# Two attentions and two expert mixtures: four separate stages against one order of events

**Profile.** One profiled execution on the slowest core, in us unless ns is written; L12 is line 12 of the kernel. 1 busy time (PEld: TensorE's weight loads), 2 busy tenths in 40 slices (PEclk: granted clock), 3 DMA queues, 4 the chain that ended last, 5 costly groups with the idle time before them and its releaser, 6 DMA issues. The chain is left out here.

```text
span 2128.5 us, 31221 instructions
## 1 busy us (share of the span) xinstructions
PE 1461.7 (69%) x12328; PEld 866.2 (41%) x12328; DVE 971.5 (46%) x1850; ACT 672.9 (32%) x882; POOL 881.7 (41%) x836
## 2 busy tenths in 40 slices
PE   1477678578676413678888888788886846966771
PEld 1245555345343301344444444344444634544441
DVE  1443474522121134767666777666636625221220
ACT  0133233112111010455555555555562221211110
POOL 2000147258888851112122111121102763588887
PEclk9787689789888755799999999999995978988885
DMA  5211345224444431121111112211104532344443
GB/s 118 56 32 42 102 122 137 61 53 68 61 62 53 43 44 47 46 66 42 41 42 42 47 42 61 57 41 37 42 7 132 151 92 71 52 62 61 60 54 32
DMA packets 181863, 132.00 MB, mean 62 GB/s; under 512 B 16849, under 2 KB 173281, under 8 KB 181730
## 3 DMA queue, kind: packets, MB, share of 16 engines
q1 hardware_dynamic: 136674, 96.54, 16.9%
q0 software_dynamic: 45056, 33.59, 12.1%
HBM read 55.86 MB, written 41.94 MB: 46 GB/s over the span
## 5 line engine op out<-in xcount | busy, mean ns | idle before, releaser
L1541 DVE TENSOR_REDUCE b_mx<-b_ps 128x2 f32<-128x768 f32 (+3 forms) x352 | 391.1, 1124 | 197.8 <-PE b_ps L1331 195.1
L1238 ACT ACTIVATE b_pT<-b_ps 128x1024 f32<-128x1024 f32 x320 | 323.1, 1022 | 239.0 <-PE b_ps L1350 237.2
L617 PE MATMUL f_ps<-f_xgT,f_wexp 128*128 128x512 f32 x512 | 283.1, 704 | 159.2 <-DVE f_hT L782 137.8
L336 POOL DMA_INDIRECT f_xg<-xn,f_tokens x256 | 246.2, 962 | 140.8 <-issue 75.6
L617 PEld LDWEIGHTS f_ps<-f_xgT,f_wexp 128*128 128x128 f32 x512 | 110.8, 228 | 288.3 <-DVE f_hT L782 145.6
L365 POOL DMA_INDIRECT out<-f_eo,f_tokens x128 | 200.2, 1564 | 54.7 <-issue 37.8
L365 POOL DMA_INDIRECT x<-f_eo,f_tokens x128 | 199.3, 1557 | 54.4 <-issue 38.1
L1323 PE MATMUL b_ps<-b_kT,b_qT 62*128 62x128 bf16 (+3 forms) x1024 | 137.3, 318 | 122.4 <-DMA b_kT<-b_parts 81.1
L456 ACT ACTIVATE f_gel<-f_ps 128x512 f32<-128x512 f32 x128 | 76.5, 598 | 435.1 <-PE f_ps L617 417.5
L1296 PE MATMUL b_ps<-b_pT,b_v 128*32 128x512 f32 (+3 forms) x2048 | 198.1, 467 | 1.6 <-ACT b_pT L1238 1.5
L1115 POOL TENSOR_TENSOR b_rstd<-b_ve,b_expo 128x4 f32<-128x4 f32 x16 | 16.8, 1049 | 419.4 <-DVE b_ve L1517 419.4
(11 more groups left out here) (235 smaller groups left out, 2102.3 us busy)
## 6 DMA issues: line engine op xcount, KB each, us to landing
f_wexp<-w_exp SPq DMA_DIRECT2D x32, 384.0 KB
b_qT<-b_parts SPq DMA_DIRECT2D x96, 128.0 KB, 2.5
b_kT<-b_parts SPq DMA_DIRECT2D x96, 128.0 KB, 2.5
f_xr<-x SPq DMA_DIRECT2D x32, 256.0 KB
xn<-f_xn SPq DMA_DIRECT2D x32, 256.0 KB
f_xn_again<-xn SPq DMA_DIRECT2D x32, 256.0 KB
x<-f_y SPq DMA_DIRECT2D x16, 256.0 KB
f_xg<-xn,f_tokens POOLq DMA_INDIRECT x256
```

Of the source, the lines that this page charges most:

```text
L336: nc.gpsimd.indirect_dma_start(xg[:, e, k, :], None, written, indices(e, k))\
L617: last = nc.tensor.matmul(ps[:, 2 + 2 * (u % 2) + half_w, :], wexp[:, s, half_w * FE + j * P:half_w * FE + (j + 1) * P], xgT[:, s, a * 512 ...
L1238: last = nc.scalar.activation(pT[:, g % RING, :], here, ACT.Exp, scale=SCALE)
L1541: last = nc.vector.tensor_reduce(mx[:, t * H + h0:t * H + h0 + heads].rearrange("p (x a) -> p a x", a=2), here.rearrange("p (a x k) -> p a ...
```

**Timings so far.**

| | before |
|---|---|
| median of 3 runs | 2131.7 us (2126.57 to 2142.53) |
| the profiled execution, its own time | 2130.21 us |
| its span in the trace | 2128.5 us |
| PE (TensorE matmul) busy | 1461.7 us (69%) |
| DVE (VectorE) busy | 971.5 us (46%) |
| POOL (GpSimd) busy | 881.7 us (41%) |
| ACT (ScalarE) busy | 672.9 us (32%) |

**Computes.**

```python
x = attn_a_x                                   # (16, 512, 128) float32
x = x + attn_a(layernorm(x))
x = x + ffn(layernorm(x))
x = x + attn_b(layernorm(x))
x = x + ffn(layernorm(x))                      # the same weights again

# attn_a: every 4th token; 64 of them form a causal segment; 16 heads of 8; biases
# attn_b: all 512 tokens of a batch, causal; q and k rotated, a decay bias on the scores
def ffn(h):                                    # E = 16 experts, hidden width 256
    scores = softmax(einsum('bsd,ed->bse', h, gate_w)).transpose(0, 2, 1)
    w, idx = top_k(scores, 64)                 # each expert picks 64 tokens of each batch
    t = take_along_axis(h[:, None], idx[..., None], axis=2)
    a = gelu(einsum('becd,efd->becf', t, Wg)) * einsum('becd,efd->becf', t, Wu)
    eo = einsum('becf,edf->becd', a, Wd) * w[..., None]
    out = zeros.at[idx].add(eo)                # scattered back by token
    shared = einsum('bsf,df->bsd', gelu(h @ Ws_g.T) * (h @ Ws_u.T), Ws_d)
    return out + shared
```

**Patch.** The four blocks become one program with one list of events that all engines walk; no loops in registers are left. Every event that uses PSUM goes through the same ring of three slots. Routing runs by groups of 8 batches: groups 0 and 1 are the two halves of f1, groups 2 and 3 those of f2. An expert now works on 4 tiles of one group at a time, 64 expert steps in all, and loads its weights anew each time. Group 0 runs ahead of attention b. The 16 experts of group 1 are put into turns -3 to 3 of attention b, the shared expert of f2 for batch b into turn b + 2, and the 16 experts of group 2 into turns 11 to 16. The last shared batch, the routing of group 3 and its 16 experts come after attention b. The shared expert uses the turned rows that the router uses, so the rows are no longer loaded back and turned a second time.

```diff
-def pipeline(eng, body, count, peel, drain):
-def moe_block(nc, tag, src, dst, xn_dram, gate_w, w_exp, w_sh, wd_sh):
-        ps = ctx.enter_context(nc.psum_tensor(f"{tag}_ps", [P, 8, 512], F32))
-        xr = sb("xr", [P, B * T, D])
-        xn_again = sb("xn_again", [P, 2, T, D])
...
-def attention_block(nc, tag, src, dst, turns, w_qkv, w_o, causal_tiles, bias=None, gates=None, keep=None):
...
+GROUPS = (8, 8, 8, 8)
+STACKS, RING = 3, 6
+XM, XG, WEXP, XGT, EO = 3, 6, 3, 3, 3
+GATHER_LEAD = 6
...
+def weave(main, extra):
+    out, taken = [], 0
+    for n, event in enumerate(main):
+        out.append(event)
+        want = len(extra) * (n + 1) // len(main)
+        out += extra[taken:want]
+        taken = want
+    return out + extra[taken:]
+def load_rows(n):
+    return [(("mload", n), None)]
+def norm_rows(n):
+    return [(("mstats", n), None), (("maggr", n), None), (("mxn", n), None)]
+def turn_rows(n):
+    return [used("mxT", n, reader="act"), used("mlg", n, reader="act")]
+def shared_up(n):
+    return [used("mgu", n, j, reader="dve") for j in range(FJ)]
+def shared_down(n):
+    return [used("mdn", n, reader="dve")]
+def route(u):
+    return ([(("soft", u, c), None) for c in range(3)] + [used("rowsT", u, reader="dve")]
+            + [(("top", u, r), None) for r in range(ROUNDS)]
+            + [(("pick", u), None), used("tokT", u, reader="dve")])
+def gathers(first, last, group):
+    return [(("gather", x), None) for x in range(first, min(last, E * (group + 1)))]
+def expert_up(x):
+    return [used("egu", x, j, reader="dve") for j in range(FJ)]
+def expert_down(x):
+    return [used("edn", x, reader="dve")]
+def expert_out(x):
+    return [(("scatter", x), None)] + gathers(x + GATHER_LEAD, x + GATHER_LEAD + 1, x // E)
+def expert_in(x):
+    return [used("xgT", x, reader="act")]
+def weights(x):
+    return [(("ew", x), None)] if x < ROUTE.experts else []
+def shared_stream(first, last):
+    out = []
+    for n in range(first, last):
+        out += shared_up(n)
+        if n + 1 < last:
+            out += turn_rows(n + 1)
+        if n + 2 < last:
+            out += norm_rows(n + 2)
+        out += shared_down(n)
+        if n + 3 < last:
+            out += load_rows(n + 3)
+    return out
+def expert_stream(first, last):
+    out = []
+    for x in range(first, last):
+        up = expert_up(x)
+        out += [up[0]]
+        if x > first:
+            out += expert_down(x - 1) + expert_out(x - 1) + weights(x + 2)
+        out += [up[1]]
+        if x + 1 < last:
+            out += expert_in(x + 1)
+    return out + expert_down(last - 1) + expert_out(last - 1) + weights(last + 2)
...
+def turn_events(whole, i, up=(), early=(), late=()):
...
+    work = []
+    if m:
+        work += [used("v", jm, reader="act")]
+    if x:
+        work += [used("xnT", jx, reader="act")]
+        work += [used("qk", jx, c, reader="act") for c in range(form.qk)]
+    if f:
+        work.insert(min(1, len(work)), used("sums", jf, reader="dve"))
+    others = weave(list(up), work) if up else work
+    heads = maxima(form.max_half if up else 5)
+    out += weave(others, heads) if others else heads
+    begun = done
+    halves = ([], [])
...
+        halves[2 * g // NG].extend(here)
+    for main, extra in zip(halves, (early, late)):
+        out += weave(main, list(extra)) if main else list(extra)
+    return out
+def build_order():
+    out, weighted, entered = [], set(), set()
+    def ready(xs):
+        some = []
+        for x in xs:
+            if x not in weighted:
+                some += weights(x)
+                weighted.add(x)
+            if x not in entered:
+                some += expert_in(x)
+                entered.add(x)
+        return some
+    for i in range(-3, A_TURNS + 1):
+        late = []
+        if i == A_TURNS:
+            for n in range(3):
+                late += load_rows(n)
+            late += norm_rows(0) + norm_rows(1) + turn_rows(0)
+        out += turn_events(False, i, late=late)
+    shared = shared_stream(0, B)
+    eight = shared.index(turn_rows(7)[1]) + 1
+    twelve = shared.index(shared_down(12)[0]) + 1
+    out += shared[:eight] + route(0)[:3]
+    out += weave(shared[eight:twelve], route(0)[3:] + gathers(0, GATHER_LEAD, 0))
+    out += ready([0]) + weights(1) + weights(2)
+    experts = expert_stream(0, E)
+    five = experts.index(expert_down(4)[0]) + 1
+    out += weave(experts[:five], shared[twelve:])
+    out += weave(experts[five:], route(1) + gathers(E, E + GATHER_LEAD, 1))
+    weighted.update(range(0, E + 3))
+    entered.update(range(E))
+    plan = {i: ([], []) for i in range(-3, B + 2)}
+    todo = list(range(E, 2 * E))
+    for i, count in zip(range(-3, B), (3, 3, 3, 2, 2, 2, 1)):
+        plan[i][0].extend(todo[:count])
+        todo = todo[count:]
+    todo = list(range(2 * E, 3 * E))
+    for i, count in zip(range(11, B + 1), (3, 3, 3, 3, 2, 2)):
+        plan[i][0].extend(todo[:count])
+        todo = todo[count:]
+    for b in range(B):
+        plan[b + 2][1].append(B + b)
+    out += ready(plan[-3][0])
+    for i in range(-3, B + 1):
+        experts, rows = plan[i]
+        up, early, late = [], [], []
+        for n, x in enumerate(experts):
+            one = expert_up(x)
+            up += [one[0]] + (expert_down(experts[n - 1]) if n else []) + [one[1]]
+            early += expert_out(x)
+        for n in rows:
+            one = shared_up(n)
+            up += [one[0]] + (expert_down(experts[-1]) if experts else []) + [one[1]]
+            early = shared_down(n) + early
+        if experts and not rows:
+            up += expert_down(experts[-1])
+        if i == 9:
+            early += route(2)[:8]
+            late += route(2)[8:] + gathers(2 * E, 2 * E + GATHER_LEAD, 2)
+        late += ready(plan[i + 1][0])
+        if 1 <= i <= B:
+            n = B + i - 1
+            late += load_rows(n) + norm_rows(n) + turn_rows(n)
+        out += turn_events(True, i, up, early, late)
+    out += shared_up(2 * B - 1) + shared_down(2 * B - 1)
+    out += route(3) + gathers(3 * E, 3 * E + GATHER_LEAD, 3)
+    out += ready([3 * E]) + weights(3 * E + 1) + weights(3 * E + 2)
+    tail = expert_stream(3 * E, 4 * E)
+    out += tail
+    return out
...
+                elif kind == "gather":
+                    x, u = j, j // E
+                    first, n_rows = ROUTE.first[u], ROUTE.size[u]
+                    wait_read(pool, ("tokT", u))
+                    for s in range(2):
+                        pool.wait_ge(m_xn_stored[s], 16 * ((first + n_rows + 1 - s) // 2))
+                    if x >= XG:
+                        pool.wait_ge(psum_filled, order.filled(("xgT", x - XG)))
+                    source = xn_of[first // B].rearrange("b n d -> (b n) d")[0:(first % B + n_rows) * N, :]
+                    for k in range(ROUTE.tiles[u]):
+                        which = bass.IndirectOffsetOnAxis(ap=tokens[:, u % 2, x % E, k:k + 1], axis=0)
+                        nc.gpsimd.indirect_dma_start(xg[:, x % XG, k, :], None, source, which)\
+                            .then_inc(gathered[x % XG], 16)
+                elif kind == "scatter":
+                    x, u = j, j // E
+                    first, n_rows = ROUTE.first[u], ROUTE.size[u]
+                    wait_read(pool, ("edn", x))
+                    pool.wait_ge(m_y_stored, 16 * (first + n_rows))
+                    target = dst_of[u].rearrange("b n d -> (b n) d")[0:(first % B + n_rows) * N, :]
+                    for k in range(ROUTE.tiles[u]):
+                        need(pool, scattered[k], 16 * ROUTE.before(x, k))
+                        which = bass.IndirectOffsetOnAxis(ap=tokens[:, u % 2, x % E, k:k + 1], axis=0)
+                        nc.gpsimd.indirect_dma_start(target, which, eo[:, x % EO, k, :], None, compute_op=ALU.add)\
+                            .then_inc(scattered[k], 16)
...
+                if kind == "xload" and j > 0:
+                    sp.wait_ge(xn_ready, j)
+                    if j >= A_TURNS:
+                        n = j - A_TURNS
+                        sp.wait_ge(m_y_stored, 16 * (n + 1))
+                        wait_scattered(sp, E * (ROUTE.group_of[n] + 1))
+                    load_x(j)
...
```

More of the change, by code:

```diff
@@ L822, in __init__ @@
                 self.uses.append((reader, counts[reader]))
-    def has(self, key):
-        return key in self.use_of
+        self.gu_keys = [key for key, _ in events if key[0] in ("mgu", "egu")]
+        exps = [key for key, _ in events if key[0] == "exp"]
+        self.ring = {key: n % RING for n, key in enumerate(exps)}
+        self.ring_free = {}
+        for n, key in enumerate(exps):
+            if n >= RING:
+                _, j, g = exps[n - RING]
+                self.ring_free[key] = max(self.nth["pv", j, s, k] for s, k in form_of(j).pv_of_group(g)) + 1
     def slot(self, key):
@@ new lines, with __init__, tile_count, before @@
+class Routing:
+    def __init__(self):
```

(170 more changed lines are left out.)

1523 lines of the change are left out of this document (519 added, 1004 removed).

**Outcome.** New time over old: 1.056, so slower.

The changed kernel takes 2249.05 us (median of 10 runs, 2241.86 to 2259.86) against 2129.01 us (10 runs of the kernel before, 2121.24 to 2142.53). The ratio is 1.056, 95% interval 1.053 to 1.059. The forecast was 2000 us.

What follows compares the result with a forecast made beforehand. GpSimd was taken to bound the experts, TensorE attention b. 245 us attention a, then 165 and 175 reach 585; 120 filling and 1005 filled turns reach 1710; 95 and 175 reach 1980; PSUM loss makes 2000 us, between 1920 and 2100.

Steps and rivals of the forecast that it cites:

- GpSimd bounds the experts, TensorE attention b; the second halves of the mixtures and f2's shared expert can go where the other is idle: Experts: GpSimd busy 32.7 of 40 us; attention b: TensorE 34.6 of 40; half of each roughly 290 us GpSimd stretch stays exposed.
- 875 had been added up: TensorE work in attention b's filled turns: 590 us attention, 37 experts, 130 shared work, 118 group 2.
- Attention a is unchanged, to 245 us: First stage of the kernel: attention a still ends at 245 us, the start of the forecast sum.
- Group 0 is through at 585 us: f1's first half after attention a: shared work and first routing 165 us, group 0's experts about 175, reaching 585 us.
- Filling attention b takes 120 us, covered by 11 experts: Start of attention b, after group 0: its 120 us of filling is covered by 11 of group 1's experts.
- The filled turns run at a density of 0.87: Attention b's filled turns: 875 us of TensorE work at 0.87 density takes 1005 us, reaching 1710 us.
- Three shared slots of PSUM cost some 20 us: Whole program: some loss at three shared PSUM slots brings the sum from 1980 to 2000 us.
- The routing of group 2 in the turns: Attention b's turns: given no term of its own; the sum names only the first routing and group 3's.
- Draining, last routing and last experts 270 us: End of the kernel: draining, last shared batch and group 3's routing 95 us, last experts 175, reaching 1980 us.
- The way to the other side: Single in-order list: engines wait on the other stage; filled turns at 0.7 density, 1250 us; total about 2300 us; slower 0.09.
- the raw sum of 1980 us: Whole kernel: all stretches added up to the last experts, before the loss at PSUM slots that makes it 2000 us.

**Why the prediction was wrong.**

The forecast was 2000 us, 6% faster; the kernel was 5.6% slower (ratio 1.056, 1.053 to 1.059).

**The step that failed.** The prediction gave the filled turns of attention b the busy share that TensorE has in attention alone, 0.87, and let 11 experts vanish in the filling of attention b. The turns ran at 0.78 and took 1114 us instead of 1005, and the filling took 216 us instead of 120. These two terms are 205 of the 241 us between the forecast of 2000 us and the profiled span of 2241 us.

**The main cause.** All engines walk one list in order, and VectorE, which empties the slots of PSUM that TensorE fills, stood again and again at a short step of the other stage. Two such steps carry most of it. Rows were loaded right ahead of their use, behind attention's own DMAs: VectorE stood about 7 us in each of ten turns, and TensorE 5.7 to 8.5 us in nine of them; with this load alone issued earlier in the turn, 3.6% (76 us) went. And the 1 us power that makes 1 / sqrt(var + eps) stood on GpSimd behind gathers and adds of 0.95 and 1.57 us each: VectorE waited 161 us for it between 640 and 1960 us, up to 37.7 us at a time, against 3.3 us in the whole kernel before; with this power alone taken off GpSimd, 4.0% (85 us) went. That kernel has 1.5 - 0.5 var on VectorE instead, which is another function and one operation, so what an exact root there leaves of the 85 us is not shown. A third part is not of the turns: attention b's constants, now loaded at the start behind the edge rows and a big copy, held attention a up; loaded first, they gave back 1.3% (28 us, give or take 10). With all three the kernel took 2072.7 us against 2145.5 us, ratio 0.964: with the simpler formula, the order that had lost 5.6% gains 3.6%.

Taking the prediction's steps in turn:

- *GpSimd bounds the experts, TensorE attention b; the second halves of the mixtures and f2's shared expert can go where the other is idle.* Right about the bounds, and the amounts of work were right: TensorE was busy 868 us in the filled turns, 875 had been added up. (The 0.96 us a gather and the 70 us of the shared down product in that sum are on the page of the kernel before, 962 ns and 69.8 us, not among the rows that it names.) Wrong in what follows. With the turns left empty, the same program took 2172.5 us, 1.4% more than the kernel before and 4.3 points less than with the turns filled. As placed, the work cost more inside than outside. How the empty turns would do with the three edits was not run, so what filling gains over them once mended is not shown.
- *Attention a is unchanged, to 245 us.* Its last output is copied at 253 us, only 8 us late, though it began late: its first exponential at 140 us against 98. The setup of attention b now stands at the head of the lists; it was priced at nothing. With its constants loaded first the stage ended at 231 us, so 20 of the 28 us won back are time that the forecast had not counted on.
- *Group 0 is through at 585 us.* 628, 43 us late: 8 of them from attention a, and 375 instead of 340 us for f1's first half. None of the edits shortened that half (379 us with all three), and why it was priced too low stays open.
- *Filling attention b takes 120 us, covered by 11 experts.* 216 us. This is the term that missed most for its size. The experts did not hide in the filling, they held it up: three waits for the power, 38, 34 and 29 us, follow each other there. Without the power on GpSimd it took about 170 us, so 50 us of the miss stay; with all three edits GpSimd is busy 118 of the 165 us that the filling then takes. The Trainium skill, page "DMA: Bandwidth & Descriptors", section "SWDGE vs HWDGE vs iDMA", has it that accumulating DMAs can only be issued from GpSimd; in this trace all 256 adds are on POOL, and so it is the small operation that must leave that engine, not the adds.
- *The filled turns run at a density of 0.87.* This took the share of busy time of attention alone, from one stretch of 40 us, and held it for the mixed turns. Over all the turns of the kernel before it was 596 of 720 us, 0.83, and by that the same sum gives 1057 us. Measured 0.78, at a granted clock of 0.87 against 0.95, and 1114 us. A shared batch in a turn cost 18 us (65.0 against 47.1 us with nothing in it); with the three edits 8.6 us (55.7), which is about its TensorE time (8 us more busy than an empty turn). With the three edits all filled turns took 1016 us at 0.84. So the price of 1005 us was nearly right for a list without these waits, and the share was a result that such a list has to earn.
- *Three shared slots of PSUM cost some 20 us.* No run shows them as a cost of their own: with the same ring 197 us were won back.
- *The routing of group 2 in the turns* was not in the sum. Its turn took 107 us against 65; there the power stood behind 24 gathers and TensorE had a gap of 24 us. With all three edits it still took 111 us against 56, and a dense row of 24 gathers accounts for 31 to 36 us of that: with the row in the next turn, the two turns took 75 and 88 us instead of 111 and 57.
- *Draining, last routing and last experts 270 us.* 283, right.
- *The way to the other side*: engines standing at waits of the other stage, a density of 0.7, 2300 us, with a chance of 9%. This was the right mechanism at too high a price: the density was 0.78 and not 0.7, and half an expert did not cost 15 us (the last 16 took 178 us, 11 each). The order of the lists held the evidence: the load and its use side by side in one turn, and the power behind the adds in GpSimd's list. 12 adds of 1.56 us and 12 gathers of 0.96 us for three experts, 30 us without the pauses between them, price the wait before any run.

Brought to a kernel before of 2129 us, the kernel with the three edits takes 2052 us, 52 above the forecast and 72 above the raw sum of 1980 us. In its profile that rest lies in f1's first half (379 us, 340 forecast) and in the filling of attention b (165 us, 120 forecast), not in the filled turns (1016 us, 1005 forecast). What makes these two long was not taken apart.

**What to carry to other kernels.**

When two stages are put into one in-order list, go through each engine's list and ask of every short step whose result another engine needs: what stands ahead of it, and for how long? A 1 us step behind 24 indirect DMAs became a wait of 20 to 38 us here. Issue loads a good part of a turn ahead of their use, and keep small links of a chain off the engine that issues long rows of DMAs, where another engine can compute them. A busy share read from one stage is no density for the mix: the first thing that the mix loses is what made that share.

**What the runs showed of the hardware.**

A dense row of gathers in attention's turns went with a slowdown of all engines, not only of GpSimd. While GpSimd issued 24 gathers in 30 us, TensorE executed 90 matmul instructions, against 516 in 55 us in an ordinary turn, with pauses of 1.1 to 2.6 us for which the profile shows no wait, and ScalarE and VectorE stood too. The cost was about the length of the row, 31 to 36 us, in either of two turns. It is no rule for every row of indirect DMAs: in f1's experts of the kernel before GpSimd was busy 32.7 of 40 us, mostly with adds and gathers, and TensorE, with fewer and longer matmuls (112), still 28.3. How it comes about is open. The Trainium skill, page "Runtime: NRT & Kernel Launch", section "Instruction fetch mechanics", says that each engine's sequencer fetches its instructions through a DMA queue of its own, mostly hidden. The profile counts one packet on the instruction queues in the 35 us around the row (1340 to 1375 us), against five in the ordinary turn of 55 us (1219 to 1274 us), so the pauses ahead of single matmuls were not one fetch each; no run here shows what they were.

The granted clock was lower behind a gap: it was 1.00 in the 5.6 us ahead of TensorE's 8 us gap shown above, 0.58 in the 5.5 us behind it, where the same pair of matmuls took 0.61 us instead of 0.38, and 1.00 again in the 4 us after that. Over the filled turns it was 0.87, against 0.95 in the turns of the kernel before.
